# A three-cycle coupling network on one core: w3 as the stationary operand, the logit on TensorE, the residual product on ScalarE, new step orders

## What was changed

In the third layer w3 is now the stationary operand and h2 the moving one; the result has its 64 features on the partitions, with 256 tokens in the lower and 256 in the upper half, so that the bias goes into the gelu and the bias matmul goes. The logit is two small matmuls with h3 stationary and a 128 x 2 matrix that holds w4 twice; the product on GpSimd and the sum on VectorE go. The output's first term, x + a * x0, becomes (a + sigma) * x0 + mean, by ScalarE; sigma is a second GpSimd operation after the reciprocal root. The two halves of a batch's mean are summed by VectorE before the global net's matmuls. All four lists of steps are rewritten: statistics stand in the same period as the scale, the final step one period later, and mix and gelu1 are split.

```diff
 PERIODS = {
     "tensor": [
-        ("product", -1, 0), ("global", -1, 2), ("product", -1, 1), ("spread", -2, 1),
-        ("spread", -3, 2), ("product", -1, 2), ("h2", -1, 0), ("product", -1, 3), ("h3", -1, 0),
-        ("h2", -2, 1), ("h2", -3, 2), ("turn", 0, 0), ("turn", 0, 1), ("h3", -2, 1),
-        ("global", 0, 0), ("h3", -3, 2), ("global", 0, 1),
+        ("logit", -2, 0), ("global", -1, 2), ("logit", -4, 2), ("product", -1, 0),
+        ("spread", -2, 1), ("spread", -3, 2), ("product", -1, 1), ("product", -1, 2),
+        ("product", -1, 3), ("h2", -1, 0), ("h2", -2, 1), ("h2", -3, 2), ("turn", 0, 0),
+        ("turn", 0, 1), ("h3", -2, 1), ("h3", -1, 0), ("global", 0, 0), ("h3", -3, 2),
+        ("global", 0, 1), ("logit", -2, 1),
     ],
     "scalar": [
-        ("product", -1, 3), ("h3", -1, 0), ("h2", -2, 1), ("h2", -3, 2), ("turn", 0, 0),
-        ("turn", 0, 1), ("global", 0, 0), ("h3", -2, 1), ("h3", -3, 2), ("global", 0, 1),
-        ("squash", -2, 1), ("squash", -1, 0), ("global", 0, 2), ("squash", -3, 2),
-        ("product", 0, 0), ("product", 0, 1), ("gelu1", 0, 0), ("h2", 0, 0), ("gelu1", -1, 1),
-        ("product", 0, 2), ("gelu1", -2, 2),
+        ("product", -1, 1), ("residual", -4, 2), ("gelu1", -1, 0, 1), ("gelu1", -2, 1, 0),
+        ("product", -1, 2), ("gelu1", -2, 1, 1), ("residual", -4, 3), ("product", -1, 3),
+        ("gelu1", -3, 2, 0), ("gelu1", -3, 2, 1), ("h2", -1, 0), ("h2", -2, 1), ("h2", -3, 2),
+        ("turn", 0, 0), ("turn", 0, 1), ("h3", -2, 1), ("h3", -1, 0), ("global", 0, 0),
+        ("h3", -3, 2), ("global", 0, 1), ("squash", -2, 1), ("squash", -1, 0), ("global", 0, 2),
+        ("squash", -3, 2), ("residual", -3, 0), ("product", 0, 0), ("residual", -3, 1),
+        ("gelu1", 0, 0, 0),
     ],
     "vector": [
-        ("scale", 0), ("stats", 1), ("turn", 0, 0), ("turn", 0, 1), ("dot", -2, 1), ("dot", -1, 0),
-        ("dot", -3, 2), ("squash", -2, 1), ("global", 0, 2), ("squash", -1, 0), ("squash", -3, 2),
-        ("mix", -1, 1), ("mix", -2, 2), ("final", -3, 0), ("final", -3, 1), ("final", -3, 2),
-        ("final", -3, 3),
+        ("final", -4, 0), ("stats", 0), ("final", -4, 1), ("final", -4, 2), ("final", -4, 3),
+        ("scale", 0), ("global", 0, 0), ("turn", 0, 0), ("turn", 0, 1), ("squash", -2, 1),
+        ("global", 0, 2), ("squash", -1, 0), ("squash", -3, 2), ("part_b", -1, 1),
+        ("part_a", -2, 2), ("part_b", -2, 2),
     ],
     "gpsimd": [
-        ("dot", -1, 0), ("stats", 1), ("dot", -2, 1), ("dot", -3, 2), ("mix", -1, 1),
-        ("mix", -2, 2),
+        ("mix", -3, 2), ("stats", 0), ("mix", -1, 1),
     ],
 }
...
# ffn_rstd (GpSimd)
+    pool.wait_ge(f.rstd_ready, m + 1)
+    pool.tensor_tensor(f.sigma[slot][:], f.var_eps[slot][:], f.rstd[slot][:],
+                       ALU.mult).then_inc(f.sigma_ready, 1)
...
# global, s == 0 (TensorE)
                             for k in range(DC):
-                                for half, of in enumerate(((slot - 1) % SLOTS, slot)):
-                                    mm = nc.tensor.matmul(global_ps[:, 0:1], f.gw1_sb[:, k, :],
-                                                          x0_sum[of][:, k:k + 1],
-                                                          start=k + half == 0, stop=k + half == DC)
+                                mm = nc.tensor.matmul(global_ps[:, 0:1], f.gw1_sb[:, k, :],
+                                                      batch_sum[:, k:k + 1], start=k == 0,
+                                                      stop=k == DC - 1)
...
# h3 and logit (TensorE)
-                        ps = cycle_ps[c][:, 0:G * H3]
-
-                        nc.tensor.matmul(ps.rearrange("p (t k) -> p t k", k=H3), f.ones_r[:],
-                                         f.b3_parts[:].unsqueeze(1).broadcast_to([BIAS_ROWS, G, H3]),
-                                         start=True, stop=False)
-                        for t in range(G):
-                            mm = nc.tensor.matmul(ps[:, t * H3:(t + 1) * H3],
-                                                  h2[c][:, t * P:(t + 1) * P], f.w3_sb[:],
-                                                  start=False, stop=t == G - 1)
+
+                        for half in range(2):
+                            tokens = slice(half * HALF_TOKENS, (half + 1) * HALF_TOKENS)
+                            mm = nc.tensor.matmul(
+                                cycle_ps[c][half * H3:(half + 1) * H3, 0:HALF_TOKENS],
+                                f.w3_sb[:], h2[c][:, tokens], start=True, stop=True)
                         mm.then_inc(h3_done[c], 1)
+                    if kind == "logit":
+                        c, = rest
+                        pe.wait_ge(h3_ready[c], m + 1)
+                        logits = cycle_ps[c][:, LOGITS].rearrange("p (h t) -> p t h", h=2)
+                        for t in range(G // 2):
+                            mm = nc.tensor.matmul(logits[:, t, :], h3[c][:, t * P:(t + 1) * P],
+                                                  f.w4_pair[:], start=True, stop=True)
+                        mm.then_inc(logit_done[c], 1)
...
# residual (ScalarE), new
+                        act.wait_ge(keep_ready, m * 2 + 1)
+                        at_least(act, y_ready, ((m - 1) * G + t + 1) * 2)
+                        nc.scalar.activation(y_part[:, t, :], x0[slot][:, t, :], ACT.Identity,
+                                             bias=f.moments[m % STAT_SLOTS][:, t, 0:1],
+                                             scale=keep[m % 2][:, t:t + 1]).then_inc(y_part_ready, 1)
...
# final (VectorE)
-                        dve.scalar_tensor_tensor(out=y_part[:], in0=x0[slot][:, t, :],
-                                                 scalar=a_b[:, 0, t:t + 1], in1=x_tile(m, t),
-                                                 op0=ALU.mult, op1=ALU.add).then_inc(y_part_ready, 1)
```

More of the change, by code:

```diff
@@ L25 @@
 BLOCK = D // 4
-BIAS_ROWS = 33
 SLOTS = 4
+STAT_SLOTS = 8
+HALF_TOKENS = G * P // 2
+LOGITS = slice(HALF_TOKENS, HALF_TOKENS + G)
 IN_PLACE = 2
@@ L214, in ffn_moments, with ffn_rstd @@
                       ALU.add).then_inc(f.var_ready, 1)
-def ffn_rstd(pool, f, m, slot):
+def ffn_rstd(pool, f, m):
+    slot = m % STAT_SLOTS
     pool.wait_ge(f.var_ready, m + 1)
@@ L887, with period_steps @@
 BEHIND = -min(step[1] for steps in PERIODS.values() for step in steps)
-def period_steps(engine_name, n, r):
+def period_steps(engine_name, n):
     for kind, ahead, *rest in PERIODS[engine_name]:
-        if isinstance(n, int) and not 0 <= n + ahead < NGROUPS:
+        m = n + ahead
+        if not 0 <= m < NGROUPS:
             continue
-        if kind in ("stats", "scale") and isinstance(n, int) and n + ahead == 0:
+        if kind in ("stats", "scale") and m == 0:
             continue
-        if kind == "global" and (r + ahead) % GROUPS != GROUPS - 1:
+        if kind == "global" and m % GROUPS != GROUPS - 1:
             continue
-        yield kind, ahead, rest
+        yield kind, m, rest
 def walk_periods(do):
     for n in range(-AHEAD, NGROUPS + BEHIND):
-        do(n, n // SLOTS, n % SLOTS)
-def batch_of(turn, r, ahead):
-    return (turn + (r + ahead) // SLOTS) * (SLOTS // GROUPS) + (r + ahead) % SLOTS // GROUPS
+        do(n)
 def ffn_phase(nc, f, x2, out):
@@ L944, in ffn_phase @@
         h2 = [sb(f"h2_{c}", [P, G * P]) for c in range(FFN_CYCLES)]
-        h3 = [sb(f"h3_{c}", [P, G, H3]) for c in range(FFN_CYCLES)]
-        h3_w4 = [sb(f"h3_w4_{c}", [P, G, H3]) for c in range(FFN_CYCLES)]
-        logit = [sb(f"logit{c}", [P, G]) for c in range(FFN_CYCLES)]
+        h3 = [sb(f"h3_{c}", [P, HALF_TOKENS]) for c in range(FFN_CYCLES)]
         token_tanh = [sb(f"token_tanh{c}", [P, G]) for c in range(FFN_CYCLES)]
@@ L957, in ffn_phase @@
         base_coupling = [sb(f"base_coupling{n}", [P, 1]) for n in range(2)]
-        y_part = sb("y_part", [P, D])
+        y_part = sb("y_part", [P, G, D])
         made_ps = [psum(f"made_ps{n}", [P, G * P]) for n in range(3)]
@@ L991, in ffn_phase, with x_tile @@
         y_stored = sem("y_stored")
+        def x_tile(m, t):
+            return x_all[:, m * G + t, :]
         block = ctx.enter_context(nc.Block())
@@ L1001, in _ @@
                              x2_view[n - IN_PLACE]).then_inc(x2_loaded[n % 2], 16)
-            def store(m, to):
+            first = IN_PLACE * GROUPS
+            for m in range(NGROUPS):
+                to = NGROUPS - first + m if m < first else m - first
                 sp.wait_ge(y_ready, m * (2 * G) + 2 * G)
[L1006 to L1015, removed]
+                sp.dma_start(out_view[to], x_all[:, m * G:m * G + G, :]).then_inc(y_stored, 16)
             sp.wait_ge(y_stored, 16 * NGROUPS)
@@ L1019, in _, with do @@
         def _(pool):
-            def do(n, turn, r):
-                for kind, ahead, rest in period_steps("gpsimd", n, r):
-                    m, slot = n + ahead, (r + ahead) % SLOTS
+            def do(n):
```

(119 more changed lines are left out.)

101 lines of the change are left out of this document (46 added, 55 removed).

## The computation

```python
def _coupling_net(h, ...):                 # 256 -> 256 -> 128 -> 64 -> 1
    h = _gelu(h @ w1 + b1)
    h = _gelu(h @ w2 + b2)
    h = _gelu(h @ w3 + b3)
    return sigmoid(h @ w4 + b4)

def _twist(x):
    o_r, o_i, p_r, p_i = split(x, 4, axis=-1)
    return concatenate([p_r, -p_i, -o_r, o_i], axis=-1)

def _ffn(x, ...):
    gf = _global_net(x.mean(axis=1, keepdims=True), ...)   # 256 -> 128 -> 64 -> 1
    out = x
    for _ in range(3):
        tf = _coupling_net(out, ...)
        combined = 0.7 * gf + 0.3 * tf
        coupling = 0.1 + adaptive_range * (combined - 0.5) * 2.0
        out = out + coupling * _twist(out)
    return out

x = x + _attn(_layernorm(x), ...)
x = x + _ffn(_layernorm(x), ...)
```

## Where the time went without the edit

| what | before |
|---|---|
| time, median of 3 runs | 925.55 us |
| span of the profiled execution (its own time is not recorded apart) | 924.4 us |
| TensorE matmul busy | 824.0 us (89%) |
| VectorE busy | 716.7 us (78%) |
| ScalarE busy | 464.4 us (50%) |
| GpSimd busy | 364.5 us (39%) |
| bias matmuls of the third layer (L1332), 640 to 860 us, 27 of them | 13.2 us busy |
| products h3 times w4 on GpSimd (L1039), 640 to 860 us, 27 of them | 20.7 us busy |

### Its profile

The page is one execution under the profiler, slowest core; times in us unless marked ns, Lnnn a source line. Parts: engine busy times, 40 slices in busy tenths (PEclk is TensorE's granted clock), DMA queues, the critical chain, the costliest instruction groups (busy, mean ns, idle before and its releaser), DMA issues. The chain is left out here.

```text
span 924.4 us, 13709 instructions
## 1 busy us (share of the span) xinstructions
PE 824.0 (89%) x4368; PEld 652.9 (71%) x4368; DVE 716.7 (78%) x1567; ACT 464.4 (50%) x1020; POOL 364.5 (39%) x377
## 2 busy tenths in 40 slices
PE   4689999999999999999999699999999999999952
PEld 3568887888888888888888467666666666666731
DVE  5779897898989979989888446967696767776575
ACT  2346565556565565656555255544454444444421
POOL 4535643465345642564430023513342333333331
PEclk9789999999999999999999899977797778777865
DMA  6000011001110111001000520000000000000001
GB/s 186 1 1 24 24 46 46 29 19 47 46 46 6 42 46 47 28 19 47 1 1 2 188 85 1 24 23 24 24 23 23 23 23 23 23 24 23 18 29 45
DMA packets 34569, 32.42 MB, mean 35 GB/s; under 512 B 3524, under 2 KB 34244, under 8 KB 34500
## 3 DMA queue, kind: packets, MB, share of 16 engines
q1 hardware_dynamic: 34500, 31.56, 10.7%
HBM read 16.88 MB, written 14.68 MB: 34 GB/s over the span
## 5 line engine op out<-in xcount | busy, mean ns | idle before, releaser
L498 ACT ACTIVATE pT_hi<-bank 128x512 fp32r<-128x512 f32 x192 | 91.2, 492 | 100.7 <-PE bank L830 91.8
L545 ACT ACTIVATE x_all<-scores_ps,neg_max 128x384 f32<-128x384 f32 (+7 forms) x128 | 94.6, 739 | 37.2 <-DVE neg_max L675 36.8
L571 DVE TENSOR_TENSOR pT_lo<-bank,pT_hi 128x512 fp32r<-128x512 f32 x192 | 100.5, 547 | 14.9 <-ACT pT_hi L498 14.9
L675 DVE TENSOR_REDUCE neg_max<-scores_ps 128x1 f32<-128x384 f32 (+7 forms) x128 | 95.9, 751 | 20.0 <-PE scores_ps L803 19.3
L830 PE MATMUL bank<-ident,x_all 128*128 128x128 f32 x576 | 91.8, 277 | 16.5 <-DVE pT_lo L571 16.2
L376 POOL TENSOR_TENSOR rope_a<-x_all,cos_sb 128x384 f32<-128x384 f32 x60 | 61.5, 1025 | 106.6 <-ACT x_all L498 102.3
L1324 PE MATMUL cycle_ps<-h,w_sb 128*128 128x512 f32 x192 | 92.4, 617 | 12.0 <-ACT h L1090 12.0
L830 PEld LDWEIGHTS bank<-ident,x_all 128*128 128x128 f32 x576 | 66.0, 141 | 28.9 <-DVE pT_lo L571 21.7
L1039 POOL TENSOR_TENSOR h_w<-h,w_sb 128x256 f32<-128x256 f32 x48 | 36.4, 759 | 119.8 <-ACT h L1104 119.8
L722 PE MATMUL oT_ps<-pT_hi,v_hi 128*128 128x512 f32 x192 | 76.9, 400 | 1.6 <-issue 1.6
L1270 PE MATMUL made_ps<-x0T_hi,w_hi 128*128 128x512 f32 x128 | 71.0, 554 | 2.7 <-DVE x0T_lo L1136 2.7
(11 more groups left out here) (132 smaller groups left out, 2177.6 us busy)
## 6 DMA issues: line engine op xcount, KB each, us to landing
x_all<-x SPq DMA_DIRECT2D x16, 512.0 KB, 4.0
out<-x_all SPq DMA_DIRECT2D x16, 512.0 KB, 2.9
x<-x_all SPq DMA_DIRECT2D x12, 512.0 KB, 2.9
x_all<-x SPq DMA_DIRECT2D x6, 1024.0 KB, 6.3
x_all<-wqkv SPq DMA_DIRECT2D x1, 512.0 KB, 5.1
sin_sb<-sin_t SPq DMA_DIRECT2D x1, 512.0 KB, 6.9
cos_sb<-cos_t SPq DMA_DIRECT2D x1, 256.0 KB, 5.7
x_all<-wo SPq DMA_DIRECT2D x1, 256.0 KB, 5.4
```

The source lines that it names most:

```text
L498: return nc.scalar.activation(out, in_, ACT.Copy)
L545: nc.scalar.activation(probs[u % 2][:, k, 0:keys], scores_ps[k % 2][:, 0:keys], ACT.Exp, bias=neg_max[:, u * G + k:u * G + k + 1], accum_o ...
L571: return dve.tensor_tensor(out, whole, hi.bitcast(F32), ALU.subtract)
L675: dve.tensor_reduce(neg_max[:, u * G + k:u * G + k + 1], scores_ps[k % 2][:, 0:keys], AX_X, ALU.max, negate=True).then_inc(max_ready, 1)
```

## Measured

Run time went down by 9.3%.

The changed kernel takes 838.71 us (median of 4 runs, 835.47 to 842.06) where the kernel before takes 924.75 us (4 runs, 923.51 to 926.52): a ratio of 0.907, 95% interval 0.902 to 0.911, or 86 us less. The profiled execution of the changed kernel took 835.47 us and its span is 833.7 us.

What follows compares the result with a forecast made beforehand. The prediction took the feed-forward half as bound by TensorE, 92% busy at clock 0.80, with one wait per period. From 925.5 us it took 16 us for work and waits and 16 us for the clock: 894, predicted 895 us, range 868 to 922.

Steps and rivals of the forecast that it cites:

- work and waits: Feed-forward half and tail: global step 5 us, shorter wait at the turn 8 us, tail 3 us, together 16 us.
- The clock term: Feed-forward half: dense third layer and shorter global step remove some low-clock stretch, about 1 us a period, 16 us.
- The wait at the turn: TensorE's 1.93 us wait each period: perhaps 0.5 us comes off, 8 us in all.
- The prediction's way to a slower kernel: Before the turn: stats, root and scale form one longer chain; 1 us more wait gives about 945 us; slower 0.13.
- TensorE's work in the third layer: Each cycle: four 256-column records about 0.9 us plus four logit records about 0.14 us each, 1.4 us, as before.
- the global net: Global step in every second period: eight records of 1.81 us halve, 0.9 us less; 7 us at that clock, estimate 5.
- The residual product: VectorE loses the y_part product, 2.0 us a period; with logit reductions 3.2 us, perhaps 0.5 us off TensorE's wait.

Runs made afterwards that it cites:

- the changed kernel with the longer wait: The changed kernel with two extra VectorE operations of 128x256 (0.35 us each) before the scale, TensorE's program unchanged: 846.49 us.

## Afterwards

### Why the prediction was wrong

The direction held, the size did not: 895 us with a range down to 868 was forecast, 839 us came. Of the 56 us between them 42 are the clock (16 us forecast, 58 us over the half) and 14 are work and waits (16 us forecast, 30 us over the half).

The main cause of the 86 us is TensorE's clock. In ten equal periods the changed kernel takes 182.25 us in place of 240.65, and the share lost to the 1.2 GHz level falls from 43.3 us (clock 0.82) to 3.6 us (clock 0.98): 39.7 of 58.4 us. Over the whole feed-forward half it is 58 of 88 us. That the clock by itself pays, and doesn't only follow shorter work, was shown by the kernel before with 14 useless matmuls put into TensorE's idle time ahead of each turn: more work, the same wait for VectorE, and 895 us in place of 922, with a clock of 0.94 and 30.6 us less lost to it in ten periods.

**The clock term** is the step that failed. The prediction read from the trace that the same eight matmuls took 1.97 us after the wait for VectorE at the turn and 1.10 us before it, called the clock the larger term, and then put down "about 1 us a period", 16 us. Nothing carried that number; the profile had it. At a mean clock of 0.80 a period of 24 us (not the 22 us assumed) loses nearly 5 us; over ten periods, at 0.82, it is 4.3 us each, and all of that is on offer when the low stretches go. They went almost wholly: 4.0 us a period, where 1 us was put down. The two pieces were in hand (the mean clock, and the sight that the low level follows the wait), but the term was guessed as "some of the stretch" instead of being bounded from above by 1 minus the clock; with such a bound (16 times 4.8 us, by an estimate) the range would have reached down to about 832 us.

**The wait at the turn** was to shrink by 0.5 us, from 1.93 us. It shrank to 1.20 us, and to 0.78 us at two of ten turns, so by 0.8 us in the mean: roughly right. The prediction's way to a slower kernel, that statistics, reciprocal root and scale in one chain would lengthen it, did not happen: the statistics ended by 718.7 us, the root on GpSimd started at 718.75 us, and the scale on VectorE at 720.33 us, right behind three output tiles that VectorE did meanwhile in 0.5 us each.

**TensorE's work in the third layer** was put at 1.4 us a cycle, as before. It is about 1.05 us. The four matmuls of 256 columns were priced at 0.9 us from the 512-column rate and took about 0.5 us: in the trace of the changed kernel the records of the two halves, which write different partitions, start in pairs about 7 ns apart, and a pair takes the 0.22 us that one was priced at. Three cycles a period make 1 us. Together with the 0.8 us off the wait this is the 1.9 us a period that isn't clock (18.7 us in ten periods), where 0.5 us for the wait and 0.3 us for the global net had been counted. It is the second term that was sized too low.

**What freed the clock.** The prediction expected it of the denser third layer and the shorter global step. The new third layer alone didn't do it: with it the kernel before took 903 us in place of 925, with waits of 2.0 us and the clock still at 0.83. A shorter wait did most of it in the old orders: with part of VectorE's product left out, so that TensorE waited 1.3 us in place of 1.93 at each turn, the kernel before took 883 us, with a clock of 0.94. But a short wait isn't enough in the new orders: the changed kernel with the old third layer took 893 us in place of 839, with waits of 0.8 to 1.2 us and a clock of 0.85. There the narrow matmuls of all three cycles stand behind the turn; in the kernel before only those of two do. And with the first output product back on VectorE the changed kernel took 891 us, with a wait of 3.17 us and a clock of 0.87. So in this change the third layer alone is worth 22 us on the old rest, all the rest (orders, residual product, halved global matmuls) 32 us on the old third layer, and both together 86 us. A reading that these runs leave standing is that idle time and thin matmuls around the turn add up to one light stretch, of which each part takes away a piece. It isn't shown: the idle time was varied by itself, but the place of the third layers in the orders and the halved global matmuls were not.

**The residual product** gains mostly by proxy. It takes longer on ScalarE (593 ns) than on VectorE (503 ns), and moving it back cost 52 us: of the 43 us in ten periods, 25.7 us are the clock that falls with the longer wait, and the other 17.4 us about the wait's own 2 us a turn.

The Trainium skill, in "TensorE: Matmul & The Clock Gate", section "HAM oscillation — how this bites in real kernels", describes a loop whose pause in every turn makes TensorE fall back to the low clock each time, so that the cost is paid once a turn instead of once. The trace agrees in kind: nine of eleven turns of the kernel before are followed by a low stretch. It differs in the cause and in the remedy: the pause here is 1.93 us for VectorE, not for a transfer, and 0.6 us less of it (883 us in place of 925, clock 0.94 in place of 0.82) was enough to free most of the clock.

### What to carry to other kernels

Where a profile shows TensorE 90% busy at a mean clock c below 1, up to 1 - c of that stretch is on offer, and it belongs in the sum as a bound before any work is counted. Look at what stands just ahead of each fall and just behind it: a wait that recurs in every period can be worth far more than its length. Here 0.6 us off it returned 3.5 us a period in the kernel before; but 0.4 us more of it cost the changed kernel only 8 us in all, so the worth has to be measured where it stands. A cheap test is to fill the idle time with useless matmuls; if the kernel gets faster, as here by 28 us, the clock was holding it back. The change repaired it with a shorter chain ahead of the wait and denser matmuls behind it, for 86 us.

### What the hardware showed that was not expected

The length of the wait alone doesn't order the clock. With the old third layer in the old orders a wait of 1.93 us gave 0.82 and 1.3 us gave 0.94, but in the new orders 0.8 to 1.2 us gave only 0.85; with the new layer and the new orders 1.6 us still gave 0.96 and 3.2 us gave 0.87, while the new layer in the old orders gave 0.83 at 2.0 us. In the kernel with the wait of 3.2 us the low stretches were short, about 3.5 us, one or two in a period, but for one of 14 us, where those of the kernel before lasted mostly 10 to 14 us; why they end sooner there is open.

Two fp32 matmuls of 64 stationary columns that write the lower and the upper 64 partitions overlap. With a wait of 1.6 us the third layers of three cycles stand together (timeline of the changed kernel with the longer wait):

```profile
691.44 1.52 PE L1335 MATMUL cycle_ps<-h,w_sb 128*64 128x256 f32 x12
692.89 1.50 PE L1344 MATMUL cycle_ps<-w_pair,h 128*128 128x2 f32 x12
```

The 1.52 us hold the end of the last record; the twelve start in six pairs, the two of a pair about 7 ns apart and the next pair 0.215 us later. That is 0.11 us for a record of 256 columns, where a 512-column record costs 0.44 us (12 in 5.31 us), so 0.22 us would be its half. The Trainium skill, in "TensorEngine Tiling (Array Packing)", section "Tiling Modes", lists 128x64 as two tiles that operate independently; this agrees, with a gain of 2, which its section "Overview" gives as the most. The logits, with 2 columns each, take as long as the layer itself, and start 0.11 us apart; so do the old layer's records of 64 columns (eight in 1.10 us). Both load 128 x 128 weights, and 2 columns cost as much as 64; that the weight load sets the 0.11 us is a likely reading, which no run tested.
